# Layer 3's sums, activation and store moved one pipeline step behind its weights, in a graph network on one core

**Trace summary.** One profiled execution on the slowest core, in us unless ns is written; L12 is line 12 of the kernel. 1 busy time (PEld: TensorE's weight loads), 2 busy tenths in 40 slices (PEclk: granted clock), 3 DMA queues, 4 the chain that ended last, 5 costly groups with the idle time before them and its releaser, 6 DMA issues.

```text
span 893.7 us, 17044 instructions
## 1 busy us (share of the span) xinstructions
PE 853.5 (96%) x6333; PEld 800.6 (90%) x6333; DVE 693.2 (78%) x1827; ACT 506.3 (57%) x1138; POOL 366.3 (41%) x377
## 2 busy tenths in 40 slices
PE   8889999999999999999999999999999999999864
PEld 8888999999999999999999999999999999999753
DVE  5838788797878879787887978787897878778523
ACT  3444756657475665746566574657557465754522
POOL 1633345444434544443454444245443434542211
PEclk9999999999999999999999999999999999999977
DMA  6010111011111101111110111111001110000000
GB/s 218 25 48 25 48 48 46 3 48 49 48 48 48 48 4 46 48 50 48 48 49 15 35 48 48 49 48 48 26 25 48 49 48 25 1 24 2 0 24 23
DMA packets 26816, 36.34 MB, mean 41 GB/s; under 512 B 864, under 2 KB 18160, under 8 KB 26736
## 3 DMA queue, kind: packets, MB, share of 16 engines
q1 hardware_dynamic: 26736, 35.27, 12.1%
HBM read 26.88 MB, written 8.39 MB: 39 GB/s over the span
## 4 chain that ended last, share of the span: by engine, by line
PE 80%; DVE 14%; issue 2%; ACT 2%; POOL 1%; DMA 0%; POOLq 0%; DVEq 0%
PE sums L1067 42%; PE proj L1033 27%; DVE prob L733 6%; PE rows L1050 4%; DVE hn L913 3%; DVE z L749 2%; PE turn L1086 2%; PE turn L1019 2%; PE turn L1122 2%; PE rows L1042 1%; DVE elu L760 1%; ACT xl L404 1%; DVE rz L747 1%; DMA x_in<-in_x 0%; DVE halves L669 0%
## 5 line engine op out<-in xcount | busy, mean ns | idle before, releaser
L1067 PE MATMUL sums<-y,prob 128*128 128x129 f32 x2048 | 258.0, 278 | 5.7 <-DVE prob L733 4.0
L1067 PEld LDWEIGHTS sums<-y,prob 128*128 128x128 f32 x2048 | 242.3, 192 | 14.9 <-DVE prob L733 7.7
L1067 PE MATMUL sums<-xl,prob 128*128 128x256 f32 (+1 forms) x1024 | 234.4, 382 | 6.7 <-DVE prob L778 5.0
L733 DVE SCALAR_TENSOR_TENSOR prob<-rows,r,mask 128x512 f32<-128x512 f32 x320 | 223.6, 743 | 2.4 <-PE rows L1050 2.3
L1067 PEld LDWEIGHTS sums<-xl,prob 128*128 128x128 f32 x1024 | 190.1, 191 | 35.0 <-issue 5.6
L1033 PE MATMUL proj<-w,hT 128*128 128x264 f32 (+2 forms) x1152 | 157.8, 293 | 3.7 <-POOL hT L346 3.0
L1033 PEld LDWEIGHTS proj<-w,hT 128*128 128x128 f32 x1152 | 147.2, 194 | 6.3 <-POOL hT L346 3.4
L346 POOL TENSOR_TENSOR hT<-whole,hT 128x512 fp32r<-128x512 f32 x62 | 78.1, 1281 | 167.9 <-ACT hT L419 167.9
L404 ACT COPY xl<-proj 128x258 f32<-128x258 f32 (+2 forms) x256 | 95.2, 372 | 65.0 <-PE proj L1033 62.2
L355 POOL TENSOR_TENSOR y<-xl,y 128x512 f32<-128x512 f32 x64 | 71.4, 1146 | 139.2 <-ACT y L432 139.2
L346 POOL TENSOR_TENSOR h2T<-whole,h2T 128x512 fp32r<-128x512 f32 x64 | 82.2, 1284 | 79.4 <-ACT h2T L419 79.3
(11 more groups left out here) (99 smaller groups left out, 1027.9 us busy)
## 6 DMA issues: line engine op xcount, KB each, us to landing
adj_in<-in_adj SPq DMA_DIRECT2D x16, 1024.0 KB, 5.1
x_in<-in_x SPq DMA_DIRECT2D x16, 512.0 KB, 3.8
out_x<-o SPq DMA_DIRECT2D x16, 512.0 KB, 2.8
prob<-in_L_gnn_W SPq DMA_DIRECT2D x1, 512.0 KB, 4.9
xl<-in_L_gnn_W SPq DMA_DIRECT2D x1, 512.0 KB, 7.4
xl<-in_L_gnn_W SPq DMA_DIRECT2D x1, 256.0 KB, 7.6
bias<-in_L_gnn_b SPq DMA_DIRECT2D x1, 256.0 KB, 7.5
bias<-in_L_gnn_b SPq DMA_DIRECT2D x1, 128.0 KB, 7.3
```

The costliest lines, as they stand in the source:

```text
L733: nc.vector.scalar_tensor_tensor(out=into[:, c, :], in0=rows_b[k][:], scalar=sc.r[:, c, i:i + 1], in1=mask[b.slot][:, c, :], op0=ALU.max, ...
L1067: last = nc.tensor.matmul(sums_b[k][:, j * n:(j + 1) * n], weight[:, c, d * P:(d + 1) * P], y(c), start=(c == 0), stop=(c == NC - 1))
```

**Timings so far.**

| what | value |
|---|---|
| time, median of 3 runs (lowest to highest) | 895.7 us (894.61 to 895.79) |
| profiled execution: its own time / its span | 895.54 us / 893.7 us |
| busy share of the span: TensorE / VectorE / ScalarE / GpSimd | 96% / 78% / 57% / 41% |
| chain that ended last: TensorE / VectorE | 80% / 14% |
| 500 to 700 us: TensorE busy, granted clock | 198.44 of 200 us, 1.00 |
| 500 to 700 us: VectorE / ScalarE / GpSimd busy | 164.52 / 122.25 / 91.27 of 200 us |
| VectorE's larger-of-two pass on layer 3's sums (128x512), mean | 688 ns, 32 of them |
| GpSimd's addition of the residual (128x512), mean | 1267 ns, 32 of them |

**Computes.**

```python
h = jnp.maximum(_layernorm(x), 0.0)
x = x + _L0_gnn_ref(adj, h, W1, ..., W2, ...)     # layers 1 and 2
h = jnp.maximum(_layernorm(x), 0.0)
x = x + _L1_gnn_ref(h, W, a, adj)                 # layer 3

def _L1_gnn_ref(h, W, a, adj):
    Wh = jnp.matmul(h, W)
    s_i, s_j = Wh @ a[:F_out, 0], Wh @ a[F_out:, 0]
    e = _leaky(s_i[:, :, None] + s_j[:, None, :])           # slope 0.2
    e = jnp.where(adj > 0, e, jnp.float32(-9e15))
    attention = jax.nn.softmax(e, axis=1)
    h_prime = jnp.einsum('bij,bjf->bif', attention, Wh)     # layer 3's sums
    return _leaky(h_prime)                                  # layer 3's output
```

**Patch.**

- Layer 3's sums, activation, residual addition and store of a graph are taken in the step behind the one that made their weights (`late`, graph t-3), up to step 16. Of the last two graphs, 14 and 15, the first half of graph 14's sums stands at the end of step 16's layer-2 sums, the second half in step 17 ahead of graph 15's sums.
- `xb` gets three buffers, `xl3` and `prob3` two each.
- ScalarE makes the leaky output in one `Prelu` straight from PSUM (the `Copy` with 0.2 and VectorE's `max` go away); GpSimd adds the residual in place. For the last graph VectorE adds it, and the store is in two halves.
- The maximum of layer 3's scores is spread at the head of the next step instead of at the end of its own, layer 3's scores are made there, and the next graph's moments come right behind them.
- Layer 2's weights are made in one run of four; the spreads of `q2` and of head 1's `q` stand ahead of head 0's sums; the next graph's normalisation stands ahead of head 0's exponential on ScalarE.
- In steps 16 and 17 TensorE gets transposes whose result nobody reads (`keep_busy`, 8, 22 and 8).

```diff
+def graph(n):
+
+    return Graph(n, n // 2, n % 2, n % 3) if 0 <= n < BATCHES else None
...
+        self.after, self.front, self.back, self.tail = graph(t + 1), graph(t), graph(t - 1), graph(t - 2)
+        self.late = graph(t - 3) if t <= BATCHES else None
+        self.last = t == BATCHES + 1
...
+def sums_order(s):
+
+    sum3 = [("sum3", a, s.late) for a in range(2)] if s.late else []
+    if s.t == BATCHES:
+        spare = [("sum3", 0, s.tail)]
+    elif s.last:
+        spare = [("sum3", 1, graph(BATCHES - 2)), ("sum3", 0, s.tail), ("sum3", 1, s.tail)]
+    else:
+        spare = []
+    return (sum3 + uses(("head0", 2), ("sum2", NC))(s) + spare
+            + uses(("head1", 2), ("head2", 2), ("head3", 2))(s))
+
+
+TURN = Ring(uses(("mask", 2), ("hn1", KC), ("elu0", 1), ("hn2", KC), ("elu1", 1), ("elu2", 1), ("elu3", 1)))
+PROJ = Ring(uses(("proj1", 2 * NC), ("proj2", NC), ("proj3", NC)))
+SUMS = Ring(sums_order)
+
+WHOLE = Ring(uses(("hn1", KC), ("elu0", 1), ("hn2", KC), ("elu1", 1), ("elu2", 1), ("elu3", 1)))
+ROWS = Ring(uses(("peak3", 1), ("row3", 1), ("peak1", 1), ("q1_0", 1), ("peak2", 1), ("q2", 1),
+                 ("q1_1", 1), ("q1_2", 1), ("q1_3", 1)))
...
-                if s.tail:
-                    sp.wait_ge(out_made, s.tail.n * 2 + 2)
-                    sp.dma_start(out_v[s.tail.n], o[:]).then_inc(out_stored, 16)
+                if s.late:
+                    sp.wait_ge(out_made, s.late.n * 2 + 2)
+                    sp.dma_start(out_v[s.late.n], o[:]).then_inc(out_stored, 16)
+                if s.last:
+                    sp.wait_ge(out_made, BATCHES * 2 - 2)
+                    sp.dma_start(out_v[BATCHES - 2], o[:]).then_inc(out_stored, 16)
+                    for a in range(2):
+                        sp.wait_ge(out_made, BATCHES * 2 - 1 + a)
+                        at = slice(2 * a, 2 * a + 2)
+                        sp.dma_start(out_v[BATCHES - 1][:, at, :], o_last[:, at, :]).then_inc(out_stored, 16)
...
+            def add_out(b, a):
+
+                pool.wait_ge(sums_free, SUMS.use(None, "sum3", a, b)[0] + 1)
+                at = slice(2 * a, 2 * a + 2)
+                nc.gpsimd.tensor_tensor(out_of(b)[:, at, :], out_of(b)[:, at, :], xb[b.third][:, at, :], ALU.add
+                                        ).then_inc(out_made, 1)
...
+                if s.t == BATCHES:
+                    add_out(s.tail, 0)
+                if s.last:
+                    add_out(graph(BATCHES - 2), 1)
...
-            def low_sums(s, a):
-
-                use, b = SUMS.use(s, "sum3", a)
+            def leaky_out(b, a):
+
+                use, k = SUMS.use(None, "sum3", a, b)
+                act.wait_ge(sums_free, use)
+                if a == 0 and 0 < b.n < BATCHES - 1:
+                    act.wait_ge(out_stored, b.n * 16)
                 act.wait_ge(sums_full, use + 1)
-                nc.scalar.activation(small[:, 2 * a:2 * a + 2, :], sums_b[b][:].rearrange("p (c f) -> p c f", c=2),
-                                     ACT.Copy, scale=SLOPE).then_inc(small_made, 1)
+                nc.scalar.activation(out_of(b)[:, 2 * a:2 * a + 2, :], sums_b[k][:].rearrange("p (c f) -> p c f", c=2),
+                                     ACT.Prelu, bias=0.0, alpha=SLOPE).then_inc(sums_free, 1)
...
-                if s.tail:
-                    low_sums(s, 0)
+                if s.last:
+                    leaky_out(graph(BATCHES - 2), 1)
+                    leaky_out(s.tail, 0)
+                    leaky_out(s.tail, 1)
                 if s.back:
                     score_exps(s.back, 1, sc2, xl2[:, :, DIM:DIM + 1])
-                if s.tail:
-                    low_sums(s, 1)
+                if s.late:
+                    leaky_out(s.late, 0)
+                    leaky_out(s.late, 1)
                 if s.back:
                     act.wait_ge(r_made[1], s.back.n + 1)
                     for c in range(NC):
                         nc.scalar.activation(xl2[:, c, 0:DIM], xl2[:, c, 0:DIM], ACT.Copy,
                                              scale=xl2[:, c, DIM:DIM + 1]).then_inc(y2_made, 1)
-                if s.front:
-                    elu_exp(0, SUMS.use(s, "head0", 1)[0])
+                if s.t == BATCHES:
+                    leaky_out(s.tail, 0)
                 if s.after and s.t != 0:
                     normalise(s.after, 0, norm1, x_in[s.after.slot], range(NC) if s.front else range(NC // 2, NC))
+                if s.front:
+                    elu_exp(0, SUMS.use(s, "head0", 1)[0])
...
-            def leaky_sums(s, a):
-                use, k = SUMS.use(s, "sum3", a)
-                dve.wait_ge(small_made, s.tail.n * 2 + (a + 1))
-                nc.vector.tensor_tensor(small[:, 2 * a:2 * a + 2, :], small[:, 2 * a:2 * a + 2, :],
-                                        sums_b[k][:].rearrange("p (c f) -> p c f", c=2), ALU.max
-                                        ).then_inc(sums_free, 1)
...
+                if s.tail:
+                    scores3(s)
+                    settle(nc.vector.tensor_scalar(keep[:], count[s.tail.slot][:], 1.0, None, ALU.min))
+                    settle(nc.vector.tensor_scalar(empty[:], keep[:], -1.0, 1.0, ALU.mult, ALU.add))
+                if s.after:
                     moments1(s)
                     moments(0, norm1)
+                if s.t == 0:
                     first_norm(s.after)
                 if s.tail:
-                    settle(nc.vector.tensor_scalar(keep[:], count[s.tail.slot][:], 1.0, None, ALU.min))
-                    settle(nc.vector.tensor_scalar(empty[:], keep[:], -1.0, 1.0, ALU.mult, ALU.add))
                     use, k = ROWS.use(s, "row3")
...
-                if s.after and s.t != 0:
-                    moments1(s)
-                if s.back:
-                    peak(s, "2", 1, xl2[:, :, DIM:DIM + 1], sc2)
                 if s.t == 0:
                     first_heads(s)
                 elif s.front:
                     head_weights(s, 0, range(0, 2))
-                if s.after and s.t != 0:
-                    moments(0, norm1)
+                if s.back:
+                    peak(s, "2", 1, xl2[:, :, DIM:DIM + 1], sc2)
                 if s.front and s.t != 0:
                     head_weights(s, 0, range(2, 4))
                 if s.back:
                     scores2(s)
-                if s.tail:
-                    leaky_sums(s, 0)
-                    leaky_sums(s, 1)
-                if s.back:
-                    weights(s, s.back, "q2", 0, 1, sc2, prob2, range(0, 2))
+                if s.back:
+                    weights(s, s.back, "q2", 0, 1, sc2, prob2)
+                if s.late:
+                    dve.wait_ge(sums_free, SUMS.use(s, "sum3", 1, s.late)[0] + 1)
                 if s.front and s.back:
                     head_out(0, 0, SUMS.use(s, "head0", 0))
-                if s.back:
-                    weights(s, s.back, "q2", 0, 1, sc2, prob2, range(2, 4))
-                if s.front and s.back:
                     head_out(0, 1, SUMS.use(s, "head0", 1))
                     head_weights(s, 1, range(0, 2))
...
-                    peak(s, "3", 2, xl3[:, :, DIM:DIM + 1], sc3)
-                    scores3(s)
+                    peak(s, "3", 2, xl3[s.back.slot][:, :, DIM:DIM + 1], sc3)
+                if s.last:
+                    dve.wait_ge(out_made, BATCHES * 2 - 2)
+                    for a in range(2):
+                        dve.wait_ge(sums_free, SUMS.use(None, "sum3", a, s.tail)[0] + 1)
+                        at = slice(2 * a, 2 * a + 2)
+                        nc.vector.tensor_tensor(o_last[:, at, :], o_last[:, at, :], xb[s.tail.third][:, at, :], ALU.add
+                                                ).then_inc(out_made, 1)
...
+            def sum3(b, d):
+
+                use, k = SUMS.use(None, "sum3", d // 2, b)
+                if d % 2 == 0 and older(use):
+                    pe.wait_ge(sums_free, use - 1)
+                for c in range(NC):
+                    if d == 0:
+                        pe.wait_ge(prob_full[2], b.n * NC + (c + 1))
+                        pe.wait_ge(y3_made, b.n * NC + (c + 1))
+                    last = nc.tensor.matmul(sums_b[k][:, (d % 2) * DIM:(d % 2 + 1) * DIM],
+                                            prob3[b.slot][:, c, d * P:(d + 1) * P], xl3[b.slot][:, c, 0:DIM],
+                                            start=(c == 0), stop=(c == NC - 1))
+                if d % 2 == 1:
+                    last.then_inc(sums_full, 1)
+
+            def keep_busy(n):
+
+                for _ in range(n):
+                    nc.tensor.transpose(proj_b[0][:, 384:512], ident[:], ident[:])
...
                     proj1(s, 0)
+                if s.tail:
+                    peaks(s, s.tail, "3", 2, sc3)
+                if s.front:
                     proj1(s, 1)
+                    proj1(s, 2)
                 if s.tail:
                     spread_row(s, "row3", sc3.rel, reach_made[2], s.tail.n + 1)
```

(125 more changed lines are left out.)

38 lines of the change are left out of this document (13 added, 25 removed).

**Effect.** Change in run time: +1.4%.

| | before | changed |
|---|---|---|
| median (lowest to highest) | 895.75 us (894.61 to 896.57) | 908.85 us (907.51 to 909.16) |
| ratio, 95% interval | | 1.0145 (1.010 to 1.019) |
| profiled span | 893.7 us | 907.0 us |
| full step (mask transposes to mask transposes) | 51.9 us | 53.2 us |

The account below looks back on a forecast made before the run. TensorE, busy for 198.4 of 200 us, was taken to set the pace; the start (-3.5), step 16 (-1.7, -1.2) and step 17 (-1.4, -1.3) summed to -9.1, giving 886.6 us, range 882 to 891.

Parts of the forecast that it names:

- No matmul goes away, so the steady steps should keep their length: Middle steps, from step 2 on: TensorE sets the pace and keeps all its matmuls, so step length should not change.
- The counter-case: 14 middle steps: normalisation ahead of head 0's exponential and layer 2's weights in one piece cost 0.9 us each; 899.2 us; slower 0.04.
- The start: Step 2: loses 32 layer-3 sums of about 7.1 us, half lost to waits for layer 2's scores; -3.5 us.
- The last two steps: Steps 16 and 17: earlier layer-2 weights, faster clock, faster sums and a shorter ending; together -5.6 us.
- Layer 2's sums in step 16: Step 16: layer 2's weights no longer queue behind a waiting VectorE pass, the rest bound by ScalarE's scaling; about -1.7 us.
- The 24 projection matmuls: Step 16: sums and dummy transposes in the gaps may bring layer 3's matmuls from 4.63 to 3.31 us; -1.2 us.
- Step 17's last sums: Step 17: 28 sums that took 7.83 us need about 6.2 by the rate of full clock; -1.4 us.
- Behind the last sum: End of step 17: GpSimd's 1.26 us addition becomes 0.7 us on VectorE, and VectorE's maximum is dropped; -1.3 us.

**Why the prediction was wrong.**

The prediction said 886.6 us (882 to 891) and faster with 0.91; the kernel took 908.9 us against 895.7 before.

**The step that failed: "No matmul goes away, so the steady steps should keep their length".** TensorE did the same work in the full steps, but in another order, and each became 1.25 us longer (638.41 instead of 623.35 us over 12 steps, +15.1 us). The main cause is one exchange on TensorE, which the prediction passed over: the row of layer 3's scores, four transposes, moved from ahead of the third quarter of layer 1's projection to behind it. ScalarE has the row's scaling ahead of that quarter's evictions, so it sat idle for 1.51 us while a filled bank waited; TensorE, two banks ahead at most, then stood in front of the fourth quarter. The projection went on 1.54 us behind the row's start instead of 0.35: a gap of 1.19 us in each step. With this exchange alone undone the changed kernel took 896.0 instead of 908.9 us; with it alone done to the kernel before, that took 914.9 instead of 895.4 us.

**It is the late row, and not merely the eviction next to it.** With ScalarE's two operations exchanged, so that it evicts the third quarter first, the kernel still took 908.5 us. The wait left that place and came back later in the step: 0.41 us ahead of the first quarter of layer 2's projection and 0.31 us behind it (1.29 and 1.83 us instead of 0.88 and 1.52), because layer 3's exponentials, which need the row, stand ahead of later evictions. A further 0.43 us came up at that projection's last quarter (1.07 instead of 0.64); this one is not the row's, since it is as long with the row back in its old place. Moving layer 3's peak back to the end of its step made no such difference: 908.1 us.

**Two smaller orders cost the rest of the middle.** With the row put back the steps were still 0.57 us longer than before (52.47 against 51.9). So the row's net cost in the changed kernel was 0.73 of the 1.25 us: without its gap TensorE came earlier and met 0.43 us more of a wait that the late row had hidden. With the next graph's moments put back too, they came to 52.28 us: a 0.61 us wait at layer 2's last quarter went, and one of 0.41 us came up at layer 2's peak. With layer 2's peak put ahead of head 0's first weights again as well, they came to 51.83 us, and the kernel took 889.05 us, 0.74% faster than before (0.54 to 0.93%). So most of the forecast gain was there (0.74% is 6.6 us, of 9.1), and was paid back in the middle. About 1 us of it may be chance: the 48 matmuls of layer 2's projection in step 16 took 6.35 us in that trace, at a granted clock of 1.00, and 7.39 us at 0.77 in those of the kernel before and of the changed one; the kernel before with the row alone moved had 6.35 us there as well.

**The counter-case had nearly the size and the wrong place.** The prediction's way to a slower kernel was 0.9 us a step from the normalisation ahead of head 0's exponential and from layer 2's weights in one run. TensorE's stretch that both bear on, from a step's mask transposes to layer 3's projection, barely changed: the projection starts 41.49 us behind them before, 41.66 us after. And with the row, the moments and layer 2's peak put back, both orders stood as changed, in steps of 51.83 us. The loss lay where the prediction had not looked, in the projection of layer 1. Its chance of 0.04 was too small: a pace-setter that is busy for 198.4 of 200 us has no slack for any wait, and the prediction looked at two of the moved orders only.

**The start was mis-sized.** Step 2 lost 32 matmuls of about 7.1 us and was to gain 3.5 us. From its mask transposes to the next step's it took 52.30 us, against 51.86 before and 53.2 for its neighbours, which is 0.9 us. TensorE waited 0.66 us for layer 2's peak and then 3.35 us for its scores: VectorE makes them behind head 0's weights, as forecast, and the forecast had put the waits at half of the 7.1 us. But some 1.5 of the 3.35 us are one 128x4 VectorE instruction that took 1.74 us there (its median is 0.23) and ended with a GpSimd addition of 2.35 us; the forecast had no such term. After that idling the granted clock was 0.72 in the next 6 us, and head 0's 32 sums took 4.48 us instead of the 3.74 of a full step, a loss that the forecast had not counted either. With the three orders put back step 2 was still only 0.7 us shorter than its neighbours (51.14 against 51.83): the small instruction took 0.23 us in it, but all four of head 0's weights (2.79 us) and a part of the next graph's moments then stood between layer 2's peak and its scores, and TensorE waited 3.46 us.

**The last two steps were right.** The forecast was -5.6 us; the stretch from step 15's mask transposes to the end shrank by 5.91 us. Layer 2's sums in step 16 ended 1.1 us earlier, counted from there (forecast 1.7): they wait for ScalarE's scaling now and no longer for the weights. The 24 projection matmuls ran at a granted clock of 1.00 instead of 0.52, in 3.16 instead of 4.63 us (forecast -1.2, measured -1.5). Step 17's last sums gained another 1.3 us (forecast 1.4): before, the clock granted over them was 0.74. Behind the last sum 5.9 us became 4.0 us (forecast -1.3, measured -1.9). That the sum fits so well is in part luck, as two terms missed by 0.6 us in opposite directions. No run leaves out the transposes whose result nobody reads, so what they did for the clock is not shown apart from the sums that moved into the same gaps.

**What stays open.** Of the 13.3 us between the two profiled spans 2.45 us lie ahead of step 1's masks. TensorE's granted clock was 1.00 from 30 to 40 us in the kernel before and 0.83 in the changed one. The kernel before with the row alone moved, which has the same orders up to there, showed 0.66 and reached step 1's masks 2.63 us late too; the changed kernel with layer 3's peak back at the end of its step, which has the changed orders up to there, reached them at 58.61 us, at 1.00 like the kernel before. So these microseconds go with the execution that was profiled and not with the change's orders. What decides that clock was not looked into.

The Trainium skill, page "Perfetto Trace Analysis", section "Optimization Strategy" (under "Identifying Performance Opportunities"), says that a gap that repeats on the engine that should be saturated can mean that there is not enough room in PSUM for the next tile. The trace agrees in part: the 0.95 us gap repeated in every full step and its releaser was a PSUM eviction; but with the same two banks and the row in its old place it was gone. A third bank was not tried.

**What to carry to other kernels.**

When the engine that sets the pace is busy for 99% of the middle, every exchange in its order is a candidate for a loss in each step, however small the work that moves: for each moved instruction, look at who reads it, and at what stands behind that reader in its queue. Four transposes moved by one quarter of a projection opened a gap of 1.2 us in each step, since the evictions that the pace-setter needs stood behind their reader; letting the reader wait behind the eviction moved the gap elsewhere and gained nothing (908.5 against 908.9 us). A change that gains once at the end (here 5.9 us) is lost to a wait of half a microsecond in a dozen steps, so check the order of the middle before sizing the end.

**What the runs showed of the hardware.**

The clock granted at the start differs between executions, also where the orders are the same. Windows from 30 to 40 us (stretch, length, busy of TensorE, its weight loads, VectorE, ScalarE and GpSimd, granted clock, DMA) of the kernel before, and of the same kernel with only layer 3's row moved, which comes up first in step 2:

```profile
30.00:40.00 10.00, 9.74 (x87) 9.54 (x88) 7.26 (x21) 4.12 (x7) 6.80 (x5) 1.00 0.16 54
```

```profile
30.00:40.00 10.00, 10.00 (x62) 10.00 (x62) 5.14 (x10) 3.06 (x5) 5.57 (x5) 0.66 0.18 54
```

TensorE got through 87 instructions in one and 62 in the other. Each is one execution. On one chip, 13 executions of the kernel before ran from 890.41 us, at a mean granted clock of 0.988, to 900.35 us at 0.973. A comparison of first steps in two single traces is only good to some 2.5 us here.

A small VectorE instruction can stretch until a GpSimd pass ends. In the kernel before, one on 128x4 elements took 0.17 us at the least and 1.26 in the median of its 16 executions. In step 11, with the GpSimd pass beside it:

```profile
570.72 1.29 POOL L346 TENSOR_TENSOR h2T<-whole,h2T 128x512 fp32r<-128x512 f32 x1 [1.08 <-ACT h2T L419]
570.78 1.26 DVE L831 TENSOR_SCALAR keep<-count 128x4 f32<-128x4 f32 x1
```

It ends 0.03 us behind the pass. In the changed kernel, where GpSimd is idle beside it in the step looked at, its median is 0.17 us. Not every VectorE instruction is held: a reduction took its usual 0.29 us in the middle of the GpSimd addition of step 2 of the changed kernel. What the two engines share there no run shows.
